# Recommendation tower: squares behind the low parts, the second layer in one piece a step, the third operand placed beside the rows, weight waits at first use

## What was changed

TensorE runs the squares' matmul right behind the low parts of the second half of layer 1, and for that ScalarE makes `squares_hl` right behind the high part of that half, and VectorE finishes it before it multiplies for the next block. `z2` was cut in three pieces of 6, 2 and 5 fields a step; now its 13 fields run at the end of the step. The third operand of the next block is placed behind the rows, not at the start of its step. `top3` moves to the next step. The five extra matmuls are issued only for n below 4 (before: up to 4), behind a wait for the sums and into another bank. ScalarE copies `h1` and `y` at other places, and takes the second part ahead of `h1t` in the first full step. TensorE's waits for W1 and the top weights, and ScalarE's for the top weights, move to where these are first read.

```diff
@@ -58,7 +58,6 @@
 M1, M2 = TOP1 // P, TOP2 // P
 TOP1_HALVES = (range(0, M1 // 2), range(M1 // 2, M1))
 
-Z2_CUTS = (0, 6, 8, FIELDS // 3)
 EARLY = 1
 DMAS_IN = 16
 ID_ROWS = BATCH // 64
@@ -497,10 +496,9 @@
                     take_third(n + 1, k + 1)
                     stack_parts(n + 1, k + 1, False)
                 take_lo(n, 1, False)
+                split_squares(n)
                 if more:
                     multiply(n + 1, k + 1, 0, False)
-                split_squares(n)
-                if more:
                     take_lo(n + 1, 0, False)
                 if more > 1:
                     take_rest(n + 2, k + 2, False)
@@ -680,22 +678,24 @@
                 else:
                     keep_outer(n, k, 1, False)
                 square(n, k, False)
-                take_h1t(n - 1)
                 if first:
                     take_second(n + 1, k + 1)
+                take_h1t(n - 1)
+                if c and k % CHUNK_BLOCKS == 1:
+                    keep_y(c - 1)
                 take_hi(n, 1, False)
+                square_hi(n, k, False)
                 if mlp:
                     keep_top1(c, 0)
                 if more:
                     keep_outer(n + 1, k + 1, 0, False)
                     keep_middle(n + 1, k + 1, False)
-                keep_sums(n - 1, k - 1, sums_c, [0])
-                square_hi(n, k, False)
-                keep_sums(n - 1, k - 1, sums_c, [1])
+                keep_sums(n - 1, k - 1, sums_c, [0, 1])
                 if mlp:
                     keep_top1(c, 1)
                 if more:
                     take_hi(n + 1, 0, False, [0])
+                keep_h1(n, False)
                 if n in TAKEN_OUT:
                     keep_hot(TAKEN_OUT[n])
                 keep_sums(n - 1, k - 1, sums_c, [2])
@@ -712,9 +712,6 @@
                     take_second(n + 2, k + 2)
                 if more and n + 1 < SPREAD_BY_ACT:
                     spread_rows(n + 1, k + 1)
-                keep_h1(n, False)
-                if mlp:
-                    keep_y(c)
 
             def keep_hot(c):
 
@@ -751,8 +748,9 @@
             spread_rows(0, 0)
             for n in range(EARLY):
                 early_step(n)
-            act.wait_ge(top_loaded, 5 * DMAS_IN)
             for n in range(EARLY, BLOCKS):
+                if n == DENSE_STEP:
+                    act.wait_ge(top_loaded, 5 * DMAS_IN)
                 c = (n - 1) // CHUNK_BLOCKS
                 step(n, n, (n + 1) // 2, c, c - 1 if c else None, BLOCKS - 1 - n)
                 if n == DENSE_STEP:
@@ -895,6 +893,8 @@
             def z2(c, fields):
 
                 if fields[0] == 0:
+                    if c == 0:
+                        pe.wait_ge(w1_loaded, DMAS_IN)
                     pe.wait_ge(sums_ready, SUMS * CHUNK_BLOCKS * (c + 1))
                     pe.wait_ge(top_free, c + 1)
                     pe.wait_ge(hot_ready, CHUNKS)
@@ -906,6 +906,8 @@
 
             def top1(c, half):
                 if half == 0:
+                    if c == 0:
+                        pe.wait_ge(top_loaded, 5 * DMAS_IN)
                     pe.wait_ge(z2_ready, c + 1)
                 else:
                     pe.wait_ge(top1_ready, M1 * c + len(TOP1_HALVES[0]))
@@ -966,22 +968,14 @@
                 mlp = c is not None and phase == 0
                 if mlp and c == 0:
                     pe.wait_ge(dense_split, 2)
-
-                def some_z2(i):
-
-                    if c is not None and phase:
-                        first = (phase - 1) * Z2_CUTS[-1]
-                        z2(c, range(first + Z2_CUTS[i], first + Z2_CUTS[i + 1]))
-
                 first = n == EARLY
                 if first:
                     layer_hi(n, 0, False)
-                else:
-                    place_outer(n, k, 1, False)
                 if mlp:
                     top1(c, 0)
-                some_z2(0)
                 turn(n - 1, n + 1)
+                if c and phase == 1:
+                    top3(c - 1)
                 if not last and not first:
                     place_outer(n + 1, k + 1, 0, False)
                 if not first:
@@ -998,25 +992,22 @@
                         if mlp:
                             top1(c, 1)
                         layer_lo(n, 1)
+                        layer_squares(n)
                         for c_, u in LOOKED_UP.get(n, ()):
                             look_up(c_, u)
-                        some_z2(1)
-                    else:
-                        if not last:
-                            place_rows(n + 1, k + 1)
-                        if mlp:
-                            for m in range(M2):
-                                top2(c, m)
-                        some_z2(2)
 
                 sum_over_d(n - 1, k - 1, between)
-                layer_squares(n)
-                if n <= CHUNK_BLOCKS:
-
-                    pe.wait_ge(product_ready, 4 * (n + 1))
-                    keep_warm(5, outer_ps[:, 2, :])
+                if not last:
+                    place_rows(n + 1, k + 1)
+                    place_outer(n + 1, k + 1, 1, False)
+                if n < CHUNK_BLOCKS:
+                    pe.wait_ge(sums_ready, SUMS * (n - 1) + 3)
+                    keep_warm(5, sums_ps[:, 0, :])
                 if mlp:
-                    top3(c)
+                    for m in range(M2):
+                        top2(c, m)
+                elif c is not None:
+                    z2(c, range((phase - 1) * FIELDS // 3, phase * FIELDS // 3))
 
             def last_step(n, c):
 
@@ -1083,8 +1074,6 @@
             pe.wait_ge(ident_loaded, DMAS_IN)
             for n in range(EARLY):
                 early_step(n)
-            pe.wait_ge(w1_loaded, DMAS_IN)
-            pe.wait_ge(top_loaded, 5 * DMAS_IN)
             for n in range(EARLY, BLOCKS):
                 c = (n - 1) // CHUNK_BLOCKS
                 step(n, n, (n - 1) // 2, c - 1 if c else None, n == BLOCKS - 1)
```

## The program it belongs to

```python
# e: 512 samples x 39 fields x 16, one looked-up row of a table per field
def _L0_rec_ref(input, W0, W1):
    x0 = h = input
    outs = []
    for W in (W0, W1):                       # 128 x 39*39, then 128 x 39*128
        Wr = W[:, :, 0].reshape(Hout, x0.shape[1], Hk)
        h = jnp.einsum('bfd,bqd,hfq->bhd', x0, h, Wr)
        outs.append(h)
    return jnp.sum(jnp.concatenate(outs, axis=1), axis=2)
...
z = _L0_rec_ref(e, L0_rec_W0, L0_rec_W1)     # 512 x 256
h = jnp.concatenate([z, dense_ctx], axis=1)  # 512 x 272
h = jnp.maximum(h @ W_top1 + b_top1, 0.0)    # 512
h = jnp.maximum(h @ W_top2 + b_top2, 0.0)    # 256
y = h @ W_top3                               # 1
```

## Where the time went without the edit

| | |
|---|---|
| median of three runs | 237.09 us |
| the profiled execution's own time | 237.91 us |
| its span | 236.1 us |
| TensorE matmul busy | 206.6 us (88%) |
| VectorE busy | 173.3 us (73%) |
| ScalarE busy | 155.4 us (66%) |
| GpSimd busy | 139.9 us (59%) |

### Its profile

The page is one execution under the profiler, slowest core; times in us unless marked ns, Lnnn a source line. Parts: engine busy times, 40 slices in busy tenths (PEclk is TensorE's granted clock), DMA queues, the critical chain, the costliest instruction groups (busy, mean ns, idle before and its releaser), DMA issues.

```text
span 236.1 us, 4153 instructions
## 1 busy us (share of the span) xinstructions
PE 206.6 (88%) x1488; PEld 152.7 (65%) x1488; DVE 173.3 (73%) x250; ACT 155.4 (66%) x327; POOL 139.9 (59%) x132
## 2 busy tenths in 40 slices
PE   0753894898988899999899899999998999999996
PEld 0231551555554577878677678787877787878995
DVE  4497996378989889898998778989878789731000
ACT  2514746486868778797887877878787868736103
POOL 3777778777777777777787777777776000000000
PEclk9975897699999999999999999999999999999999
DMA  4751695100000100010000010100000000000000
GB/s 121 155 202 14 177 386 154 11 11 13 4 10 7 12 8 9 6 16 6 9 8 10 6 12 6 12 7 10 7 8 7 0 0 3 0 0 4 0 3 0
DMA packets 9305, 8.47 MB, mean 36 GB/s; under 512 B 5507, under 2 KB 8195, under 8 KB 9156
## 3 DMA queue, kind: packets, MB, share of 16 engines
q1 hardware_dynamic: 4760, 6.64, 9.1%
q0 software_dynamic: 4096, 1.06, 4.9%
q10 hardware_dynamic: 428, 0.50, 0.8%
HBM read 7.85 MB, written 0.01 MB: 33 GB/s over the span
## 4 chain that ended last, share of the span: by engine, by line
PE 57%; DVE 5%; ACT 4%; issue 3%; DVEq 0%; ACTq 0%
PE top_ps L902 9%; PE sums_ps L877 7%; PE h_ps L845 7%; PE h_ps L852 6%; PE h_ps L846 6%; PE h_ps L1049 4%; PE outer_ps L829 3%; PE top_ps L928 2%; PE turn_ps L868 2%; PE top_ps L915 1%; PE top_ps L920 1%; ACT products_hi L550 1%; PE turn_ps L807 1%; DVE stack L415 1%; PE h_ps L840 1%
## 5 line engine op out<-in xcount | busy, mean ns | idle before, releaser
L324 POOL DMA_INDIRECT emb<-table,rows_sb x128 | 139.7, 1091 | 42.0 <-issue 38.7
L444 DVE TENSOR_TENSOR products_lo<-products,products_hi 128x1024 fp32r<-128x1024 f32 (+1 forms) x54 | 53.2, 1006 | 19.5 <-ACT products_hi L550 16.6
L550 ACT ACTIVATE products_hi<-products 128x1024 fp32r<-128x1024 f32 (+1 forms) x54 | 46.5, 880 | 14.7 <-issue 9.3
L845 PE MATMUL h_ps<-products_hi,w_hi 128*128 128x512 f32 x86 | 41.9, 487 | 0.0
L432 DVE TENSOR_TENSOR products<-outer_ps,kept 128x1024 f32<-128x1024 f32 x32 | 38.8, 1211 | 2.6 <-ACT kept L550 1.9
L550 ACT ACTIVATE sums<-sums_ps 128x320 f32<-128x320 f32 x61 | 26.6, 437 | 12.3 <-PE sums_ps L877 11.3
L846 PE MATMUL h_ps<-products_hi,w_lo 128*128 128x512 f32 x86 | 34.3, 399 | 0.0
L902 PE MATMUL top_ps<-sums,w_sb 128*128 128x128 f32 x234 | 31.4, 279 | 0.5 <-issue 0.5
L902 PEld LDWEIGHTS top_ps<-sums,w_sb 128*128 128x128 f32 x234 | 29.4, 192 | 2.4 <-issue 1.2
L852 PE MATMUL h_ps<-products_lo,w_hi 128*128 128x512 f32 x86 | 26.0, 405 | 0.0
L877 PE MATMUL sums_ps<-diag,h1t 64*128 64x160 f32 x248 | 25.2, 322 | 0.0
(11 more groups left out here) (109 smaller groups left out, 285.9 us busy)
## 6 DMA issues: line engine op xcount, KB each, us to landing
w_sb<-w SPq DMA_DIRECT2D x1, 2496.0 KB, 12.0
emb<-table,rows_sb POOLq DMA_INDIRECT x128
wtop_sb<-wtop SPq DMA_DIRECT2D x2, 512.0 KB
parts<-hot_sb SPq DMA_DIRECT2D x45, 7.0 KB, 1.8
hot_all<-rows_dram SPq DMA_DIRECT2D x1, 672.0 KB
sums<-hot_table ACTq DMA_DIRECT2D x1, 464.0 KB, 3.9
sums<-w_ab SPq DMA_DIRECT2D x1, 448.0 KB, 5.3
sums<-w_ba SPq DMA_DIRECT2D x1, 448.0 KB, 6.3
```

Of the source, the lines that this page charges most:

```text
L324: nc.gpsimd.indirect_dma_start(emb[k][:, j, :], None, table, bass.IndirectOffsetOnAxis(ap=rows_sb[:, n, j:j + 1], axis=0),).then_inc(gathe ...
L444: nc.vector.tensor_tensor(products_lo[h][:, tiles, :], products[h][:, tiles, :], products_hi[h][:, tiles, :].bitcast(F32), ALU.subtract).t ...
L550: return nc.scalar.activation(out_, in_, ACT.Copy)
L845: nc.tensor.matmul(h1_ps[:], w0_hi[:, w, :], hi, start=(w == 0 and not exact), stop=False)
```

## Timing with the edit

New time over old: 1.0166, so slower.

The changed kernel takes 241.32 us (median of 4 runs, 240.42 to 242.68), against 237.44 us for the kernel before, timed with it. The ratio is 1.0166, with a 95% interval of 1.0094 to 1.0239: it is slower, by some 4 us. The profiled execution took 242.68 us with a span of 240.9 us.

The account below looks back on a forecast made before the run. The prediction took TensorE to bound the kernel from about 78 us on, with gains mainly in the start. It summed 2.3 + 1.25 + 1.0 - 1.2 = 3.3 us won, so 233.8 us, range 230.8 to 236.6 us.

Parts of the forecast that it names:

- the 2.3 us won at the start: Steps up to 4: of block 2's 3.3 us sooner placement, gathers and VectorE let about 2.3 us through.
- the 1.25 us of extra matmuls: Step 4, where TensorE is full: the five extra matmuls that fall away save 1.25 us.
- the two small ones, 1.0 and 1.2 us: Later steps: top3's waits go, winning 1.0 us; TensorE idling for ScalarE's copy of z2, three times, is charged 1.2 us.
- TensorE bounds the kernel from 78 us on, and there the change only reorders: From about 78 us: TensorE, busy 12.29 of 12.30 us, bounds the kernel; reordering its matmuls leaves gains to the start.
- Block 2 can be placed near 42.8 us, not 46.09 us: Start: without the W1 wait, block 2's stack hangs on its gather and could be placed 3.3 us sooner.
- The waits for the copy of h1 vanish and add nothing: Three early steps: TensorE's 4.3 us of waits for layer 1's copy vanish, adding nothing to the 2.3 us let through.
- The way to slower: Full steps: ScalarE, held at z2's copy or a gather, delays VectorE; 0.5 us in each of twelve steps, giving 239.8 us.

## Review

### Why the prediction was wrong

The prediction said 233.8 us, faster than the 237.1 us of before. Measured was 241.32 us, 1.66% slower. Of the terms of its sum, the 2.3 us won at the start came to 0.55 us and the 1.25 us of extra matmuls to nothing; the two small ones, 1.0 and 1.2 us, were about right; and the price of the new order had no term.

**The main cause.** Two reorderings took work out of gaps that it had filled. Putting both back, the squares' place and `z2` in three pieces with `top3` behind them, brought 236.99 us, a ratio of 0.9986 (0.9956 to 1.0016) to the kernel before. All of the loss lies in these two. The squares' part is shown by itself: moving them earlier on ScalarE and VectorE in the kernel before, and nothing else, cost 0.94% (0.51% to 1.37%). It left VectorE idle for 0.63 us a step while ScalarE rounds a product, lengthened steps 2 and 3 by 0.66 us each, and in the profiled execution step 4 by 1.65 us, at a granted clock of 0.88. The price of `z2` by itself is less sharp. With the squares alone put back, ten runs went from 237.84 to 242.83 us with a median of 242.25, and the ratio, 1.0045 (0.9993 to 1.0098), leaves a loss open; with `z2` back too the median was 236.99 us. The trace names what is lost there: with the squares back and `z2` in one piece, TensorE waited 2.08, 1.73 and 1.73 us for the copy of h1 where a first piece of `z2` (1.50 us) had stood, and with `z2` in three pieces these waits were gone.

**"TensorE bounds the kernel from 78 us on, and there the change only reorders."** This is the step that failed most. TensorE was 12.29 of 12.30 us busy because its matmuls had been laid over the waits of a chain through ScalarE and VectorE. A full engine shows that its order fits, not that any order would. In the new order three of the transposes (`turn`) that open a step waited 4.3 us for `diag`, the next block's operand of the sums over d (2.59 us the longest). From the turn after step 3 to the end the kernel before took 158.4 us; the new order took 163.7 us, and with the same matmuls to the last (the five extra ones put back in step 4) and the clock at 1.00 in the whole stretch, 161.2 us. So some 2.8 us are the order's own and the other 2.5 us go with the clock: in the profiled execution of the change it fell to a mean of 0.88 and 0.86 in steps 4 and 5, which took 1.57 and 1.38 us more than before.

**"The five extra matmuls that fall away save 1.25 us."** They saved nothing. Put back in step 4, they left the time where it was (241.03 against 241.32 us), and TensorE's wait at the end of that step shrank from 2.59 to 1.02 us. They had lain in the shadow of the chain that ends in `diag`.

**"Block 2 can be placed near 42.8 us, not 46.09 us."** Right: it was 43.08 us. The reason given held too, that block 2 hangs on its gather: ScalarE took it at 40.74 us, as before at 40.75 us, though its last part was issued 0.8 us sooner and the W1 wait was gone. The landing is not fixed, though: with the squares put back, where the last part was issued 1.1 us sooner still, ScalarE took it at 39.82 us, and block 2 was placed at 41.93 us. The DMA engines were 0.88 busy from 34 to 38 us, with the weights that the start no longer waits for. That the weights delay the gather is argued, not shown, as no run moved them. The Trainium skill says in DMA: Bandwidth & Descriptors, Queues, rings and completion order, that each DMA engine takes turns between the queues that have work for it. The traces fit that: beside 2.5 MB of weights, ScalarE took block 2's gather 3.9 us (before) and 4.7 us (after) behind the end of its last issue, while the gathers of the changed kernel have a median of 2.4 us to landing. No run here shows the taking of turns itself.

**"Of 3.3 us, 2.3 us come through by step 4, for the gathers and VectorE let no more pass."** Block 2 was placed 3.01 us sooner, the lead was 2.06 us at step 2, but only 0.55 us at step 4, and the gathers weren't what held it. Block 3's last gather was issued by 46.7 us and taken at 49.80 us, 3.1 us later, with a median of 2.4 us to landing on the page after. Two other things took the lead: VectorE's gap, with which steps 2 and 3 grew by 0.68 and 0.83 us, and the place of the clock's dip. The wait for W1 (3.5 us) had become one for the stack (4.43 us), and behind it TensorE was granted 0.66 of its clock from 42 to 46 us. The kernel before has as deep a dip there (0.57), but placed block 2 only after it, at 46.09 us, and then needed 3.93 us to the second sums, where the changed kernel needed 5.54 us, with the squares (0.33 us) in them. With the squares and `z2` as before and only the start's parts new, the stretch from 42 to 46 us had 0.50, the next one 0.66, and a lead of 3.33 us shrank to 0.80 us by step 2. With only the squares put back and `z2` left in one piece, a program that is the same up to there, the clock was 0.61 and then 0.96, and the lead at step 2 was 2.8 us.

**"The waits for the copy of h1 vanish and add nothing."** Half right. They vanished, and in the same places TensorE waited 2.7 us for `diag` made by ScalarE, later 4.3 us for `diag` made by VectorE; and the extra matmuls, put behind the copies of the sums, waited 2.1 us for these.

**"top3's waits go, 1.0 us; z2's copy costs 1.2 us."** `top3` waits no more, and TensorE waited 1.2 us in three places for the copy of z2. Both terms came out in size, the second by luck: three waits of 0.6 us would have been 1.8 us, and they were 0.4 us each. Both are small beside the chain that was missed.

**The way to slower** was given 0.07. It named ScalarE held by z2's copy or a gather, at 0.5 us in each of twelve steps, and 239.8 us. The loss lay elsewhere: against a lead of 2.06 us at step 2, steps 2 to 5 lost 4.46 us together, and the ten steps from 6 to 15 lost 2.37 us, of which 1.5 us is work that step 4 had left undone.

### What to carry to other kernels

- Before a short pass is moved forward on an engine, look at what it stands between. If the next operation waits for another engine's answer to the one before, the pass fills that gap for free, and ahead of the gap it costs about its length (0.75 us of work, 0.63 to 0.66 us a step here).
- "Busy all the time" doesn't say that an engine bounds a stretch. Follow the chain through the other engines under it and compare its length with the work laid over it; here 3.2 us of matmuls (0.48, 1.25 and 1.50) had hidden one, and with them gone the stretch from the step's second sums to its turn still took 3.61 us, not 3.83.
- Taking a wait off the start is worth only what the next arrival allows: here the wait for a weight turned into one for a gather, and a dip of the clock that had ended before the gathered block was placed now fell on the work behind it.

### What the runs showed of the hardware

- TensorE's granted clock, which falls from its level of 2.4 GHz to that of 1.2 GHz and back, made the same work cost more. Step 5 of the change took 12.23 us at a mean of 0.86 (0.50 from 92 to 94 us), and 10.92 us at 1.00 with the extra matmuls in step 4. Step 4 took 13.66 us at 0.88, and 11.95 us at 1.00 with the third product's high part taken earlier. So each of the two dips cost about 1.3 to 1.7 us. The Trainium skill says in TensorE: Matmul & The Clock Gate, What's actually happening, that the gate is set by how busy the engine has been recently. The trace agrees for two of the falls: the one in step 5 follows a wait of 2.59 us, and the one from 43 us a wait of 4.43 us. The fall at the start of step 4 follows waits of 1.51 and 0.84 us, and in another run a wait of 2.18 us was followed by no fall.
- Whether it fell was not fixed by the program. Through step 3 the change and its variant with the extra matmuls run the same program, with the same 12.70 us in step 3, yet step 4 had a clock of 0.88 in one and 1.00 in the other. How often it fell may still depend on the program, which is not shown for certain: a mean clock of 0.957 over the whole run stood in 1 of the 38 runs of the kernel before that were timed beside the experiments, in 5 of 10 of that kernel with the squares' early pass, and in 3 of 4 of the changed kernel.
